# VectorE alone forms the spectral product; TensorE makes the turned first half with a second table, into one odd fold buffer

**Trace summary.** How to read it: one execution, slowest core, us unless ns; L and a number is a source line. 1 busy time by engine, 2 the same in 40 slices (tenths; PEclk the granted TensorE clock), 3 DMA queues, 4 the chain that set the end, 5 groups by cost and what they waited for, 6 DMA issues and landing times.

```text
span 1278.5 us, 16336 instructions
## 1 busy us (share of the span) xinstructions
PE 1115.3 (87%) x5424; PEld 919.4 (72%) x5424; DVE 833.8 (65%) x1466; ACT 406.6 (32%) x728; POOL 725.7 (57%) x500
## 2 busy tenths in 40 slices
PE   6999696569999999999897125999999999999996
PEld 4886232228888888888786115898988989898986
DVE  3663996927999999999469776544444454444443
ACT  3321121122333333332265000253444444443432
POOL 2230999927767777766544105266656656565632
PEclk9999897879999999999987555899999999999999
DMA  7100010243311001110434101265455354433322
GB/s 255 62 1 1 1 33 11 56 133 107 96 34 38 31 31 31 31 31 10 131 119 148 68 0 50 53 201 129 106 111 139 56 136 78 120 79 56 77 46 25
DMA packets 69357, 93.29 MB, mean 73 GB/s; under 512 B 5652, under 2 KB 57620, under 8 KB 69320
## 3 DMA queue, kind: packets, MB, share of 16 engines
q1 hardware_dynamic: 51304, 60.96, 15.2%
q0 software_dynamic: 18016, 31.86, 13.0%
HBM read 65.29 MB, written 23.31 MB: 69 GB/s over the span
## 4 chain that ended last, share of the span: by engine, by line
PE 76%; DVE 11%; POOL 7%; issue 3%; ACT 2%; DMA 1%; SPq 0%; DVEq 0%; POOLq 0%; ACTq 0%
PE ps L1319 26%; PE ps L1441 18%; PE ps L1457 11%; PE ps L1458 6%; PE ps L1241 4%; PE ps L1287 2%; PE ps L1276 2%; DVE qkv L820 1%; PE ps L1423 1%; DVE arena L1063 1%; PE ps L1343 1%; DVE arena L820 1%; POOL arena L401 1%; PE ps L1403 1%; POOL arena L357 1%
## 5 line engine op out<-in xcount | busy, mean ns | idle before, releaser
L1441 PE MATMUL ps<-arena_rounded,w_high 128*128 128x384 f32 (+1 forms) x768 | 212.1, 357 | 2.1 <-DVE arena_rounded L820 2.1
L571 POOL TENSOR_TENSOR kv_low<-arena,kv_high 128x512 fp32r<-128x512 f32 x128 | 186.0, 1482 | 38.7 <-ACT kv_high L652 38.7
L1319 PE MATMUL ps<-kv_high,toep_high 128*128 128x512 f32 (+1 forms) x512 | 194.0, 379 | 11.3 <-POOL kv_low L571 11.3
L1319 PE MATMUL ps<-kv_low,toep_high 128*128 128x512 f32 (+1 forms) x512 | 194.0, 379 | 0.0
L1319 PE MATMUL ps<-kv_high,toep_low 128*128 128x512 f32 (+1 forms) x512 | 193.3, 377 | 0.0
L621 POOL DMA_INDIRECT out<-arena x80 | 126.4, 1580 | 101.9 <-DVE arena L820 94.5
L1172 DVE SCALAR_TENSOR_TENSOR hidden_low<-ps,hidden_high 128x384 fp32r<-128x384 f32 (+1 forms) x192 | 115.5, 602 | 101.3 <-ACT hidden_high L789 100.9
L820 DVE TENSOR_TENSOR arena<-qkv 128x512 f32 (+1 forms) x128 | 136.7, 1126 | 22.6 <-SPq L334 22.6
L1441 PEld LDWEIGHTS ps<-arena_rounded,w_high 128*128 128x128 f32 x768 | 141.3, 191 | 13.3 <-issue 2.5
L789 ACT ACTIVATE hidden_high<-ps 128x384 fp32r<-128x384 f32 (+1 forms) x192 | 101.2, 527 | 128.0 <-PE ps L1441 128.0
L610 POOL DMA_INDIRECT qkv<-row_scratch,arena x80 | 82.6, 1033 | 98.2 <-DVE arena L1134 72.3
(11 more groups left out here) (192 smaller groups left out, 2071.4 us busy)
## 6 DMA issues: line engine op xcount, KB each, us to landing
arena<-ssm_scratch SPq DMA_DIRECT2D x32, 320.0 KB, 3.1
arena<-in_u SPq DMA_DIRECT2D x8, 1024.0 KB, 6.3
qkv<-in_w SPq DMA_DIRECT2D x16, 512.0 KB, 5.1
qkv<-in_w SPq DMA_DIRECT2D x8, 1024.0 KB, 8.8
row_scratch<-qkv SPq DMA_DIRECT2D x4, 1056.0 KB, 5.5
qkv<-arena SPq DMA_DIRECT2D x16, 256.0 KB, 3.4
row_scratch<-arena SPq DMA_DIRECT2D x4, 1024.0 KB, 6.2
out<-qkv SPq DMA_DIRECT2D x4, 1024.0 KB, 8.9
```

The costliest lines, as they stand in the source:

```text
L571: nc.gpsimd.tensor_tensor(kv_parts[s][1][:, quarter], kv_flat[s][:, quarter], kv_parts[s][0][:, quarter].bitcast(F32), ALU.subtract).then_ ...
L1319: last = mm(ps[:, 4 * s + g, (lo - 2 * g) * B * 64:BANK], toep_parts[s][a][:, o * P:(o + 1) * P], kv_parts[s][x][:, src], start=n == 0 and ...
L1441: last = mm(ps[:, f % 4, 0:width], w1_parts[q][a][:, dc * F + f * P:dc * F + (f + 1) * P], xeT_parts[x][dc][:, 0:width], start=dc == 0 and ...
```

**Starting point.**

- median of 3 runs: 1280.42 us (1279.45 to 1281.97)
- the profiled execution: 1280.7 us, its span 1278.5 us
- frequency stage, first forward matmul to last copy's start: 113.17 to 273.46 us
- share of the span busy: PE, DVE, ACT, POOL: 87%, 65%, 32%, 57%

**Task.**

```python
h = _layernorm(x) * (1 + ca) + sa
q, k, v = h @ Wq.T + bq, h @ Wk.T + bk, h @ Wv.T + bv        # (as einsum in the original)
kk_f = jnp.fft.rfft(ssm_k_kernel, n=n, axis=-1)              # 256 channels
k_f = jnp.fft.rfft(k, n=n, axis=-1)
shift_k = jnp.fft.irfft(kk_f * k_f, n=n, axis=-1)[..., :l]
k = shift_k + ssm_k_D[:, None] * k
...                                                          # outer products k x v, a second convolution, times q
...                                                          # then a mixture of experts, 8 experts, top 2
```

**Change tried.** GpSimd has nothing to do in the frequency stage any more. VectorE runs `spectral_product` on all 256 channels, and its turn step is gone: a second table `dft_turned` holds the exchanged and signed columns of `dft`, and after each forward matmul TensorE adds the turned transform of the first half to the second half's columns of the same bank. SyncE loads the table (1 MB) in stage 0, once the transposes of three rows are done. `spec` moves up by 2048 words to make room for it, which leaves one buffer for the odd folds: those of row b now wait for all of inverse(b - 1).

```diff
@@ constants
+    flip = np.tile(1.0 - 2.0 * (p % 2), HALF // 2 // P).astype(np.float32)
+    turned = np.concatenate([-flip * forward[:, HALF // 2:], flip * forward[:, :HALF // 2]], axis=1)
@@ buffers
-        spec = region(R1, 4096).rearrange("p (j h e) -> p j h e", j=JT, h=2)
-        folded_even, folded_odd_0, folded_odd_1 = (region(start, 2048).rearrange("p (j h e) -> p j h e", j=JP, h=2)
-                                                   for start in (R2, R2 + 2048, IT + 2048))
+        dft_turned = region(R1, 2048).rearrange("p (c m) -> p c m", c=CT)
+        spec = region(R1 + 2048, 4096).rearrange("p (j h e) -> p j h e", j=JT, h=2)
+        folded_both = [region(start, 2048).rearrange("p (j h e) -> p j h e", j=JP, h=2) for start in (R2 + 2048, IT + 2048)]
@@ spectral_product (VectorE alone, all of D)
-            for i, (to, source) in enumerate(((real, imag), (imag, real))):
-                factor = sign[:, 1 - i:2 - i]
-                if engine is nc.vector:
-                    last = engine.scalar_tensor_tensor(spec[:, to, 1, e], spec[:, source, 0, e], factor, spec[:, to, 1, e],
-                                                       ALU.mult, ALU.add)
...
-            shape = [P, JR, 2, width]
+            shape = [P, JR, 2, D]
...
                 if b >= 1 and parity == 0:
-                    eng.wait_ge(conv_psum, CT * (b - 1) + CT // 2)
+                    dve.wait_ge(conv_psum, CT * (b - 1) + CT // 2)
+                if b >= 1 and parity == 1:
+                    dve.wait_ge(conv_psum, CT * b)
@@ SyncE, stage 0
+            sp.wait_ge(hT_psum, 4 * (B - 1))
+            sp.dma_start(dft_turned, K["dft_turned"].rearrange("(c p) m -> p c m", p=P)).then_inc(turned_in, 16)
@@ GpSimd, stage 1
-            pool.wait_ge(kk_spec_ready, 1)
-            for b in range(B):
-                spectral_product(pool, nc.gpsimd, chain.link, b, slice(SPLIT, D), D - SPLIT)
@@ ScalarE, spec_out
-                        act.wait_ge(parity_used, 2 * b + 2)
+                        act.wait_ge(parity_used, b + 1)
@@ TensorE, forward
-                        last = mm(ps[:, n % 4].rearrange("p (h e) -> p h e", h=2), dft[:, c, j * P:(j + 1) * P], halves,
-                                  start=c == parity, stop=c == CT - 2 + parity)
+                        mm(ps[:, n % 4].rearrange("p (h e) -> p h e", h=2), dft[:, c, j * P:(j + 1) * P], halves,
+                           start=c == parity, stop=False)
+                        last = mm(ps[:, n % 4, D:2 * D], dft_turned[:, c, j * P:(j + 1) * P],
+                                  tile_view[:, c, b, 2 * D:3 * D], start=False, stop=c == CT - 2 + parity)
```

More of the change, by code:

```diff
@@ L66 @@
 ARENA = 27648
-SPLIT = 184
 def constants():
@@ L85, in constants @@
         "dft": forward,
+        "dft_turned": turned,
         "idft": np.ascontiguousarray(forward.T),
         "ident": np.eye(P, dtype=np.float32),
-        "sign": np.stack([1.0 - 2.0 * (p % 2), 2.0 * (p % 2) - 1.0], 1).astype(np.float32),
         "group_ones": same.astype(np.float32),
@@ L237, in adaln_block @@
         group_before = sb("group_before_sb", [P, P])
-        sign = sb("sign_sb", [P, 2])
         eps = sb("eps", [P, 1])
@@ L277, in adaln_block @@
                              "mod_ready", "mod_out"))
-        ident_in, wo_in = sem("ident_in"), sem("wo_in")
+        ident_in, wo_in, turned_in = sem("ident_in"), sem("wo_in"), sem("turned_in")
         kkT_ready, kk_spec_psum, ssm_ready, ssm_out = (
@@ L281, in adaln_block @@
                              "kk_spec_psum", "ssm_ready", "ssm_out"))
-        kk_copied, kk_spec_ready = sem("kk_copied"), sem("kk_spec_ready")
+        kk_copied = sem("kk_copied")
         x_in = [sem(f"x_in{i}") for i in range(2)]
@@ L290, in adaln_block @@
             sem(n) for n in ("spec_psum", "spec_ready", "parity_used", "conv_psum", "conv_ready", "k_turned"))
-        fold_ready = [[sem(f"fold_ready{parity}_{who}") for who in ("dve", "pool")] for parity in range(2)]
+        fold_ready = [sem(f"fold_ready{parity}") for parity in range(2)]
         toep_in = [sem(f"toep_in{i}") for i in range(2)]
@@ L350, in adaln_block, with join_parities @@
         real, imag = slice(0, JR), slice(JR, JT)
-        def join_parities(engine, dst, src, part, e):
-            even, odd = (parity_tiles(src[:, part, :, e], o) for o in range(2))
+        def join_parities(dst, src, part):
+            even, odd = (parity_tiles(src[:, part], o) for o in range(2))
             mid = part.start + JR // 2
-            engine.tensor_tensor(dst[:, part.start:mid, :, e], even, odd, ALU.add)
-            return engine.tensor_tensor(dst[:, mid:part.stop, :, e], even, odd, ALU.subtract)
+            nc.vector.tensor_tensor(dst[:, part.start:mid], even, odd, ALU.add)
+            return nc.vector.tensor_tensor(dst[:, mid:part.stop], even, odd, ALU.subtract)
@@ new lines, in folded, with spectral_product, tt @@
+            return folded_both[parity]
+        def spectral_product(dve, link, b):
+            def tt(o, a, b_, op):
+                return nc.vector.tensor_tensor(o, a, b_, op)
+            dve.wait_ge(spec_ready, JT * b + JT + 4)
+            join_parities(spec, parity_spec, real)
+            link(join_parities(spec, parity_spec, imag))
+            dve.sem_inc(parity_used, 1)
+            shape = [P, JR, 2, D]
+            k_re, k_im = (kk_view[:, part].to_broadcast(shape) for part in (real, imag))
+            s_re, s_im, t0, t1 = spec[:, real], spec[:, imag], tmp[0], tmp[1]
+            tt(t0, k_re, s_re, ALU.mult)
+            link(tt(t1, k_im, s_im, ALU.mult))
+            link(tt(t0, t0, t1, ALU.subtract))
+            tt(t1, k_re, s_im, ALU.mult)
+            link(tt(s_re, k_im, s_re, ALU.mult))
+            link(tt(s_im, t1, s_re, ALU.add))
@@ L394, in spectral_product @@
             for parity, op in enumerate((ALU.add, ALU.subtract)):
                 if b >= 1 and parity == 0:
-                    eng.wait_ge(conv_psum, CT * (b - 1) + CT // 2)
+                    dve.wait_ge(conv_psum, CT * (b - 1) + CT // 2)
+                if b >= 1 and parity == 1:
+                    dve.wait_ge(conv_psum, CT * b)
                 for part, v in enumerate((t0, s_im)):
                     j = part * JP // 2
-                    last = engine.tensor_tensor(folded(b, parity)[:, j:j + JP // 2, :, e], v[:, 0:JP // 2], v[:, JP // 2:JP], op)
+                    last = tt(folded(b, parity)[:, j:j + JP // 2], v[:, 0:JP // 2], v[:, JP // 2:JP], op)
@@ L402, in spectral_product @@
                 link(last)
-                eng.sem_inc(fold_ready[parity][engine is nc.gpsimd], 1)
+                dve.sem_inc(fold_ready[parity], 1)
         def w_piece(q, part, piece):
@@ L439, in _ @@
             sp.dma_start(idft, K["idft"].rearrange("(j p) t -> p j t", p=P)).then_inc(idft_in, 16)
-            for dst, name in ((sign, "sign"), (group_ones, "group_ones"),
+            for dst, name in ((group_ones, "group_ones"),
                               (group_before, "group_before"), (digit_int, "digit_int"),
@@ L454, in _ @@
             sp.wait_ge(mod_out, 16)
-            sp.wait_ge(consts_in, 16 * 8)
+            sp.wait_ge(consts_in, 16 * 7)
+            sp.wait_ge(turned_in, 16)
             sp.wait_ge(idft_in, 16)
@@ L468, in _ @@
                         sp.dma_start(dst, k_stage[half * P // 2:(half + 1) * P // 2, parity::2]).then_inc(k_turned, 16)
-            sp.wait_ge(parity_used, 2 * B + 2)
+            sp.wait_ge(parity_used, B + 1)
             load_toeplitz(0)
@@ L883, in _ @@
             dve.sem_inc(spec_ready, 4)
-            dve.sem_inc(parity_used, 2)
+            dve.sem_inc(parity_used, 1)
             dve.sem_inc(k_turned, 64)
@@ L918, in _ @@
             for part in (real, imag):
-                last = join_parities(nc.vector, kk_view, kk_parity_view, part, slice(0, D))
+                last = join_parities(kk_view, kk_parity_view, part)
             link(last)
-            dve.sem_inc(kk_spec_ready, 1)
             for b in range(B):
-                spectral_product(dve, nc.vector, link, b, slice(0, SPLIT), SPLIT)
+                spectral_product(dve, link, b)
             stage_end(dve, 1)
@@ L1282, in inverse @@
                     if i % 2 == 0:
-                        for who in range(2):
-                            pe.wait_ge(fold_ready[i // 2][who], b + 1)
+                        pe.wait_ge(fold_ready[i // 2], b + 1)
                     pe.wait_ge(conv_ready, CT * b + i + 1)
```

**Predicted.** The prediction saw the stage bound by GpSimd and VectorE slowing each other, with TensorE idling. Cheaper VectorE rows against 28.0 us more TensorE time put the last copy 8.6 us earlier: 1280.4 - 8.6 = 1271.8 us, range 1268 to 1277.

**Outcome.** New time over old: 0.9913, so faster.

The changed kernel takes 1269.74 us (median of 4 runs, 1266.7 to 1270.81), the kernel before in the same session 1279.99 us: a ratio of 0.9913, 95% interval 0.9893 to 0.9934. That is 10.2 us less by the medians, 11.1 us by the ratio, where 8.6 was forecast. The profiled execution took 1270.81 us with a span of 1269.0, 9.5 us less than the span of before.

A forecast was written before the change was run, and what follows sets the result against it.

The forecast's parts named there:

- VectorE's price: Frequency stage on VectorE alone: 2.27 us per 2048 elements, 1.22 per 1024, 23.4 us a row against 30.24 for row 0.
- The extrapolation from 512 elements: VectorE's instruction time: 0.69 us for 512 elements plus 1.03 ns for each further element.
- the 1.68 us: VectorE's shortest instruction on 1472 elements, taken as the undisturbed rate and used to get 1.03 ns per element.
- TensorE's price: Forwards: 32 narrow 256-column records each at 0.219 us, 7.0 us more per forward, 28.0 us for four.
- The rival of a dear narrow matmul: Forwards: a narrow matmul costs as much as a wide one, 26.9 us on the path, 1298.7 us; chance 0.04.
- The rule on weight loads: TensorE: loads overlap matmuls only when the row group differs, never here, so added records would cost about twice as much.
- The layout in time: Stage timeline: inverse(3) starts near 248.6 us, last copy at 264.8 instead of 273.46, 8.6 us less.
- The single odd buffer's 4.4 us: Row 2's odd folds on VectorE wait for all of inverse(1), delaying row 3's join from 223.3 to 227.7 us.
- The load of the table: Load of `dft_turned`, issued at about 65 us and needed at 113: hidden, costing 10.6 us at most if uncovered.
- the 16.24 us of the pause of 10.22 us: inverse(3) after 9.9 us idle was given inverse(0)'s time to its last copy after 10.22 us idle, low clock included.
- The premise that the rest moves forward by the same amount: Behind the stage, DMA, barrier and stage 2 are a fixed row, moving forward by what the stage gains.
- the 28 us that the table adds on TensorE: Four forwards, each 20.74 us with the narrow matmuls, 7.0 more: 28.0 us more TensorE time.

The follow-up runs named there:

- e1: Kernel before, with only GpSimd taken out of the stage: VectorE runs the product on 256 channels and keeps the turn, two odd buffers; 1252.69 us, ratio 0.9785.
- e3: Changed kernel, plus GpSimd multiplying 512 words of a free place by themselves 48 times during the stage, nobody waiting; 1282.10 us, ratio 1.0019.
- e5: Changed kernel, with only row 2's odd folds written elsewhere, into row 3's k columns; 1265.36 us, ratio 0.9881.
- e2: Kernel before, with only the second table and single odd buffer; VectorE and GpSimd still share the channels 184 to 72; 1276.18 us, ratio 0.9970.
- e6: Changed kernel, row 2's folds in spare columns, rows 0 and 1 turned on VectorE, rows 2 and 3 on TensorE; 1245.57 us, ratio 0.9730.

**Why the prediction was right.**

**What bounded the kernel.** The forecast began with GpSimd on the chain and both engines slowed by each other. e1 shows it: without GpSimd, one engine does the work of two in 26.0 us a row, where VectorE's row 0 took 30.2 us and GpSimd's 33.7 (127.97 to 161.62). GpSimd's was the longer one, so fewer channels for GpSimd might have helped too. No such split was run.

**VectorE's price.** Forecast 2.27 and 1.22 us and 23.4 a row; measured 2.289, 1.22 and 23.5. The extrapolation from 512 elements held, and e3 shows the reason given for it, GpSimd's silence. One of its points was read as undisturbed without a look at GpSimd: in the stretch of the 1.68 us GpSimd was busy 8.71 of 9.00 us, with an instruction that did not slow VectorE (last section). The point lay on the line all the same, so this did no harm.

**TensorE's price.** Forecast 0.219 us a narrow record; measured 0.215, also between wide ones. The rival of a dear narrow matmul falls. The rule on weight loads that the prediction took from the Trainium skill (TensorE: Matmul & The Clock Gate, section "The mechanism"), overlap only where the row group differs, does not describe this stream. From 190 to 211 us the matmuls are busy for all 21.00 us and the loads, of the same full array, for 12.47 of them, so they lie beside the matmuls. The same section also lets a load into the background weight buffer run ahead, which would fit; no run here shows whether that is what happens.

**The layout in time.** VectorE's waits were forecast as 9.7, 8.6 and 4.4 us and are 9.51, 8.50 and 4.43. inverse(3) was forecast for 248.6 and starts at 248.50. The single odd buffer's 4.4 us is confirmed by e5. The load of the table, priced at 10.6 us at the most, took 5.1 after its issue at 65 us; it was hidden.

**Where it was off.** The last copy starts at 264.17 instead of 264.8. The term is inverse(3) after its pause: I took the 16.24 us of the pause of 10.22 us, and it was 264.17 - 248.50 = 15.67. Over the stage that makes 9.3 us instead of 8.6. The premise that the rest moves forward by the same amount held only roughly: the first matmul of stage 2 comes 8.7 us earlier (276.04 instead of 284.71), and the span is 9.5 shorter, since the way from the last copy to that matmul took 0.6 us longer and the unchanged code behind it 0.8 us less. Why is not traced, and neither is the rest, up to the 10.2 by medians; the runs of the changed kernel spread over 4 us, more than this difference. That the medians lie no further from the forecast is in this part luck.

**What the forecast left unsaid.** It was right on the sum and named the 28 us that the table adds on TensorE, but it didn't ask what VectorE would do with the turn left to it. e1 and e2 show that the change is one part that gains 27 us and one that alone gains 4 and on top of the first costs 17, the single odd buffer included.

**What to carry to other kernels.**

Before splitting an elementwise stage over VectorE and GpSimd, price VectorE alone from an instruction that ran with GpSimd silent: here it took 2.29 us for 2048 elements alone and 2.43 for 1472 in company, and dropping the second engine was worth 27 us. Work moved from one engine to another has to be priced on the path at each place, not once: the turn costs 7 us of TensorE or 2.5 us of VectorE a row, and the best of these versions gives it to VectorE in rows 0 and 1, where it keeps forward(0) and forward(1) short, and to TensorE in rows 2 and 3. When the last wait of a pipeline is for a buffer, look for data that has been read for the last time; here that was worth 10 us without a byte more memory.

**What the runs showed of the hardware that was not expected.**

**A pause on TensorE.** Its cost does not follow its length. An inverse takes 13.90 us with no pause ahead, and the 1.18 us before forward(2)'s second half cost nothing. After 3.46, 3.56 and 3.64 us an inverse took 15.70 each time, after 5.50 us 16.32, after 8.01 us 16.36, after 9.78 us 15.63 in the changed kernel and 16.53 after 9.77 us in e3, after 14.90 us 16.98 in e2. So a pause of 3.5 us already costs 1.8 us, and longer ones 1.7 to 3.1. The cost is about half of the time that the granted clock stays at 0.50 (1.2 GHz) once TensorE works again: about 3.3 us in the changed kernel, 4.7 in e5, 6.0 in e2. And the clock need not fall in the pause. These are stretches of e1 around its 3.56 us before inverse(0), then of e5 from the start of inverse(3):

```profile
147.50:150.90 3.40, 0.00 (x0) 0.00 (x0) 3.28 (x3) 0.00 (x0) 0.00 (x0) 1.00 0.00 0
151.00:152.00 1.00, 1.00 (x3) 0.52 (x4) 1.00 (x1) 0.00 (x0) 0.00 (x0) 1.00 0.00 0
152.00:155.00 3.00, 3.00 (x5) 1.08 (x4) 2.85 (x4) 0.00 (x0) 0.00 (x0) 0.52 0.00 0
```

```profile
244.60:249.00 4.40, 4.38 (x5) 1.85 (x6) 2.36 (x2) 0.00 (x0) 0.00 (x0) 0.50 0.00 0
```

In e1 the clock was 1.00 in the pause and for the first microsecond of inverse(0), and fell only then. In e2 and e6 it was 0.50 from 114 to 116 us, after the pause of about 1.95 us at the start of the stage; the same pause cost nothing in the other runs. What decides how long the clock stays low stays open.

**VectorE and GpSimd side by side.** Which of the two pays depends on the instruction. With GpSimd multiplying 512 elements (e3), both pay: 0.74 us on 2048 elements of VectorE and 0.78 on 1024, and 1.04 becomes 2.61 on GpSimd. In the kernel before, GpSimd's turn begins with two TENSOR_SCALAR, which read one tile of data and not two. The pair ran once beside VectorE's turn (row 0) and once beside its product (row 1):

```profile
133.94 2.57 POOL L378 TENSOR_SCALAR arena<-arena,sign_sb 128x288 f32<-128x288 f32 x2 [0.23 <-POOL arena L357]
167.38 5.64 POOL L378 TENSOR_SCALAR arena<-arena,sign_sb 128x288 f32<-128x288 f32 x2 [0.21 <-POOL arena L357]
```

Beside the product GpSimd took 5.64 us for what it did in 2.57 before, while VectorE's L388 and L389 took 1.68 and 1.79 us in the same stretch, against 2.77 to 2.89 for five of the six product instructions beside GpSimd's two-input ones in e2. Here GpSimd alone paid, and GpSimd was on the chain.
